# GpSimd's order of small work: the root first, the plain rows later, four scatters behind the root

### Which function is being tuned?

```python
x = x + rwkv(layernorm(x))      # inside: norm, token shift, WKV recurrence, residual, norm, channel mix, residual
x = x + ffn(layernorm(x))       # inside: norm, attention, residual, norm, top-2 of 8 experts, residual

def _layernorm(x, axis=-1, eps=1e-05):
    m = jnp.mean(x, axis=axis, keepdims=True)
    v = jnp.var(x, axis=axis, keepdims=True)
    return (x - m) / jnp.sqrt(v + eps)
# in ffn, for the experts
probs = jax.nn.softmax(xt @ Wg, axis=-1)
wts, idx = jax.lax.top_k(probs, K)
h1 = jax.nn.gelu(jnp.einsum('td,edf->etf', xt, W1) + b1[:, None, :])
ye = jnp.einsum('etf,efd->etd', h1, W2) + b2[:, None, :]
```

### Which lines change?

In the head's norm GpSimd makes only the twice applied root in slot 21; the plain root and the plain rows move into a new step, `head_rows`, behind the token shift of slot 22.5. In the second norm of the tail the plain root moves from slot 19 to the step of slot 31.5 that uses it. The scatters 4 to 7 of elements 0, 2, 4 and 6 move from slot 20 to slot 21, where the steps of a slot run ahead of its scatters, so they come behind the head's root. Nothing is computed that was not before.

```diff
             def head_norm(b):
                 own_h.begin(b)
                 pool.wait_ge(h_stats.sem, h_stats.at(b, 1))
                 rstd_twice(own_h, mvH, rsH).then_inc(h_rstd.sem, 1)
+
+            def head_rows(b):
+                own_h.begin(b, 1)
                 rstd_once(own_h, mvH, rsH)
                 own_h.wait()
                 own_h.end()
...
                 rstd_twice(own_a, mvA, rsA).then_inc(a_rstd.sem, 1)
+
+            def residual_2(b):
+                own_a.begin(b, 4)
                 rstd_once(own_a, mvA, rsA)
+                own_a.wait()
                 own_a.end()
-
-            def residual_2(b):
-                own_a.begin(b, 6)
-                own_a.wait()
                 for c in range(NT):
...
             for b in (0, 2, 4, 6):
                 plan(b + 1, 16, put, b, range(4))
-                plan(b + 1, 20, put, b, range(4, 8), (22,) if b == 6 else ())
+                plan(b + 1, 21, put, b, range(4, 8), (22,) if b == 6 else ())
...
-            HEAD = {21: (head_norm,), 22.5: (head_shift,), 28: (head_sigmoid,)}
+            HEAD = {21: (head_norm,), 22.5: (head_shift, head_rows,), 28: (head_sigmoid,)}
```

### What does the profiler show before the change?

The page is one execution under the profiler, slowest core; times in us unless marked ns, Lnnn a source line. Parts: engine busy times, 40 slices in busy tenths (PEclk is TensorE's granted clock), DMA queues, the critical chain, the costliest instruction groups (busy, mean ns, idle before and its releaser), DMA issues.

```text
span 958.1 us, 16011 instructions
## 1 busy us (share of the span) xinstructions
PE 806.9 (84%) x5376; PEld 509.1 (53%) x5376; DVE 688.9 (72%) x1379; ACT 597.7 (62%) x1016; POOL 417.2 (44%) x496
## 2 busy tenths in 40 slices
PE   2668999788989998889999999998998888798882
PEld 1535454334555654355556555655565554468881
DVE  5468768977897779878977888788876566435533
ACT  2124547554977785638776887688768875475441
POOL 6535332446334436663444453546542233024354
PEclk9775889989999998979999999999999998599997
DMA  6601421990522300015233321153334720112232
GB/s 183 194 11 50 133 77 49 346 314 34 174 91 93 100 23 17 9 37 180 92 103 109 102 95 59 34 188 103 106 100 163 246 83 31 37 50 65 82 91 83
DMA packets 101967, 99.02 MB, mean 103 GB/s; under 512 B 7503, under 2 KB 88830, under 8 KB 101886
## 3 DMA queue, kind: packets, MB, share of 16 engines
q1 hardware_dynamic: 97790, 89.60, 29.5%
q0 software_dynamic: 4096, 8.40, 2.8%
HBM read 59.48 MB, written 38.49 MB: 102 GB/s over the span
## 4 chain that ended last, share of the span: by engine, by line
PE 45%; DVE 21%; ACT 20%; issue 8%; POOL 2%; another core or an unknown queue 2%; DMA 1%; SPq 1%; DVEq 0%; POOLq 0%; ACTq 0%
PE psV L1268 8%; DVE QA L1557 7%; PE psB L1256 7%; ACT PT L1037 6%; PE psY L1347 5%; ACT H L1065 4%; PE psA L1116 4%; PE psA L1184 3%; PE psB L1240 3%; PE psA L1337 3%; ACT L1065 3%; PE psA L1104 2%; PE psA L1169 2%; PE psB L1337 2%; ACT L1037 2%
## 5 line engine op out<-in xcount | busy, mean ns | idle before, releaser
L1557 DVE TENSOR_REDUCE QA<-psB 128x2 f32<-128x1024 f32 x256 | 312.2, 1220 | 123.6 <-PE psB L1240 115.0
L1037 ACT ACTIVATE PT<-psB 128x1024 f32<-128x1024 f32 x256 | 261.9, 1023 | 134.3 <-PE psB L1256 120.9
L1256 PE MATMUL psB<-Q,KT 32*128 32x512 f32 x512 | 133.3, 517 | 36.4 <-ACT PT L1037 23.3
L1240 PE MATMUL psB<-KT,Q 24*128 24x512 f32 x512 | 135.1, 522 | 28.1 <-DVE QA L1557 26.9
L1268 PE MATMUL psV<-PT,VA 128*32 128x512 f32 x1024 | 146.8, 647 | 0.6
L1347 PEld LDWEIGHTS psY<-WB,H 128*128 128x128 f32 x792 | 98.9, 197 | 36.4 <-ACT H L1065 22.8
L1347 PE MATMUL psY<-WB,H 128*128 128x128 f32 x792 | 111.3, 288 | 7.1 <-ACT H L1065 6.0
L857 POOL DMA_INDIRECT YG<-outs,IDX x64 | 64.5, 1007 | 115.1 <-ACT PT L1037 56.2
L1256 PEld LDWEIGHTS psB<-Q,KT 32*128 32x128 f32 x512 | 49.4, 190 | 117.8 <-ACT PT L1037 79.7
L844 POOL DMA_INDIRECT pairs<-ZM,IDX x64 | 65.0, 1016 | 60.0 <-ACT PT L1037 43.3
L1337 PE MATMUL psA<-MX,WB 128*128 128x128 f32 x536 | 72.2, 287 | 16.8 <-ACT H L1065 16.8
(11 more groups left out here) (200 smaller groups left out, 1400.5 us busy)
## 6 DMA issues: line engine op xcount, KB each, us to landing
WB<-w_rows SPq DMA_DIRECT2D x61, 578.0 KB
pairs<-XT SPq DMA_DIRECT2D x2, 5120.0 KB, 18.5
outs<-XT SPq DMA_DIRECT2D x2, 5120.0 KB, 33.5
XT<-pairs SPq DMA_DIRECT2D x99, 64.0 KB
outs<-YT SPq DMA_DIRECT2D x99, 64.0 KB
w_rows<-WB SPq DMA_DIRECT2D x8, 578.0 KB, 3.2
RW<-w_rows SPq DMA_DIRECT2D x8, 578.0 KB
RW<-in_L_attn_x_dram SPq DMA_DIRECT2D x8, 256.0 KB, 2.9
```

Of the source, the lines that this page charges most:

```text
L1037: act.activation(PT[:, (c % 2) * G + j:(c % 2) * G + j + 2, :], psT, ACT.Exp, scale=SCALE).then_inc(t_taken.sem, 1)
L1240: pe.matmul(dst[:, h, :], chunk(Q1[r, g, :], c), KT[r, g, :], start=True, stop=True).then_inc(s_full.sem, 1)
L1256: pe.matmul(psT[:, h, :], chunk(KT[r, g, :], c), Q2[r, g % 2, :], start=True, stop=True).then_inc(t_full.sem, 1)
L1557: dve.tensor_reduce(QA[:, c, g * G + j:g * G + j + 2, RM], plain(b, i), AX_X, ALU.max).then_inc(s_taken.sem, 1)
```

### How long did it take before?

| | before |
|---|---|
| time, median of 3 runs (us) | 970.49 (968.93 to 971.17) |
| time of the profiled execution (us) | 959.78 |
| its span (us) | 958.1 |
| TensorE busy (matmul) | 806.9 (84%) |
| VectorE busy | 688.9 (72%) |
| ScalarE busy | 597.7 (62%) |
| GpSimd busy | 417.2 (44%) |
| chain that ended last | TensorE 45%, VectorE 21%, ScalarE 20%, issue 8%, GpSimd 2%, DMA 1% |

### Faster or slower?

Slower: a run takes 1.2% more time than it did.

The kernel became slower: 978.49 us (median of 10 runs, 973.12 to 981.63) against 966.59 us for the kernel before (10 runs, 959.13 to 971.17). The ratio is 1.0125, with a 95% interval of 1.009 to 1.0161: 12 us, where 3.5 had been forecast.

A forecast was written before the change was run, and what follows sets the result against it. TensorE, VectorE and ScalarE, passing attention blocks to each other, were taken as the bound. Late rows (5 us, a third caught up) against a shift freed by about half a microsecond in two turns: about 3.5 slower, 974.0 us, range 969.8 to 977.5.

The forecast's parts named there:

- The earlier root buys nothing: Head's norm: the root, done at 430.76, is used by VectorE only at 433.74, so having it earlier gains nothing.
- Rows late for TensorE in turns 1, 3 and 5, 5 us in all: Later scatters delay SyncE's row loads; rows arrive 2.5, 0.5 and about 2 us late, stopping TensorE and the attention.
- The head's rows behind the shift fall in idle time and free the shift: Head's rows, moved behind the token shift, cost nothing and free the shift by about half a microsecond in two turns.
- Weights have some 3 us to spare: Weight loads, also in SyncE's queue, have some 3 us of slack, so their delay costs nothing.
- The plain root delays one product by 1.4, inside a slack of about 1.7: Tail's plain root, moved to slot 31.5, delays one product by 1.4 us, within about 1.7 of slack.
- A third should be caught up in idle time: Of the 5 us that late rows cost in three turns, a third is regained in idle time.

### Why was the prediction wrong?

The forecast of a slower kernel was right in direction and off by a factor of 3.4 in size: 3.5 us forecast, 12 measured (978.49 against 966.59 us), above the range of 969.8 to 977.5.

**The main cause.** The scatters that close a group of elements stand behind the head's root, and SyncE, which waits for the last of them, shifts its whole list: rows, weights, the stores of the previous group. The largest single step of the loss came through the stores. In the trace after, the chain of waits runs from the last scatter (641.33) through SyncE's list, the stores (landed at 662.08), the gather, the sigmoid, the plain root and rows and the product to VectorE's scan (673.30). Measured by VectorE's row maxima of the attention, paired with those of the kernel before in order of time, the full change lost 6.4 us between 627 and 674: 2.0 by the late rows, and 3.6 at that scan. Putting the scatters back to slot 20 while the tail's plain root was in its old slot as well took the kernel from 973.72 to 968.52 us (ratios to the kernel before 1.0119, interval 1.0082 to 1.0156, and 1.0031, interval 0.999 to 1.0071); putting them back alone took the full change from 978.49 to 971.82 us (ratios 1.0125 and 1.0085, whose intervals overlap). So they cost some 4 to 7 of the 12 us; what the rest is made of is not settled by the times.

**The earlier root buys nothing: right.** In the kernel before the root was done at 430.76 and used at 433.74, 3 us later, and none of the kernels that have it became faster than the kernel before.

**Rows late for TensorE in turns 1, 3 and 5, 5 us in all: right for turn 5, not steady in the others.** In the trace of the full change the waits were 1.63, 0.47 and 1.91 us, 4.0 together, against 2.5, 0.5 and 2 forecast. The wait of turn 5 returns with 1.90 to 2.00 in all three other kernels that kept the scatters late. The waits of turns 1 and 3 do not return: these three kernels show 0.24, 0.15 and none in turn 1, and none in turn 3. In the kernel with the gathers moved, the same program up to 640 us, TensorE ran at 1.2 GHz (granted clock 0.5) from 244.2 to 247.6, just ahead of the rows of turn 1, and came too late itself to wait for them. The traces of all kernels with the scatters in slot 20 have none of these waits.

**"The head's rows behind the shift fall in idle time and free the shift": the gain did not come.** In turn 5 the shift did begin sooner (0.08 us after its input was ready, 0.49 before), but with these rows alone moved the lag behind the kernel before stayed at 9.3 us there, so nothing was gained. That kernel took 968.52 against 964.33 us, ratio 1.0031 (0.999 to 1.0071): a cost of its own is neither shown nor excluded by the time, and the traces put about 1 us on it in turn 4.

**"Weights have some 3 us to spare", and nothing else follows the rows: the step that failed.** The prediction followed SyncE's queue to the weights and stopped. The next items on it are the stores of the previous group's last tiles. In turn 5 SyncE issued those 5.9 us behind TensorE's first tile transposes (648.68 to 654.57), where it had been 2.5 (635.12 to 637.65). A gather of GpSimd waits for them, and GpSimd works in order: behind the gather stood the sigmoid, now begun 4.4 us after its input was ready, where it had been 0.2, then the plain root and rows and the product EV. The product ended at 673.27, and VectorE's scan waited 3.55 us. With the three gathers moved behind the products and all else as changed, the scan waited 0.19, and the trace lost 3.6 instead of 6.4 us in this stretch. With the gathers in place and only the tail's plain root back, the sigmoid was held for 2.0 us and the scan waited 0.43: the late stores alone used up the slack, so that what the root ahead of the product adds, 1.6 us with its gaps, counts in full in the 3.55. A late transfer was priced by its first consumer; it had a second one.

**"The plain root delays one product by 1.4, inside a slack of about 1.7": wrong.** In the turn that begins near 360 the product came 2.0 us later against the work around it: 1.56 from the root and the gaps beside it, and 0.45 because the plain rows now took 4.13 instead of 3.68. That was more than the slack, so the scan waited 0.18. Worse, it then ran 2.10 instead of 1.52, as it now began 0.06 us behind the start of a GpSimd product. The trace prices this at about 0.85 us in each turn; the whole time does not confirm that amount (the root alone moved: 965.25 against 966.18 us, interval up to 3.7 slower; the root back while the scatters stayed late: 4.8 us by the medians, 0.6 by the ratios). So this part's mechanism is shown and its price in the whole time stays open, between nothing and some 5 us.

**"A third should be caught up in idle time": wrong.** At the four scan passages between 248 and 627 nothing of the 0.85 was taken back before the next one. TensorE, VectorE and ScalarE hand blocks to each other in order, and at these places the delay of one stayed.

**TensorE's clock was left out.** In the full change three stretches of 1.2 GHz lie between 370 and 408, where before had one: of the 5.4 us lost between the row maxima at 359 and 403 of before, 4.3 came in three steps inside these stretches (0.8, 2.0 and 1.5). Windows of 4 us after, with the granted clock in the column behind the five engines:

```profile
368.00:372.00 4.00, 3.22 (x20) 1.44 (x20) 3.26 (x3) 2.02 (x2) 3.19 (x3) 0.82 0.11 33
372.00:376.00 4.00, 3.91 (x20) 1.77 (x20) 3.23 (x7) 2.09 (x3) 0.00 (x0) 0.50 0.00 0
```

At 0.50 (1.2 GHz) the group of eight products with V at 370.87 took 1.94 us instead of 1.07. This loss is not steady, though. By 433 the full change had lost 5.7 us since 359, and the kernel with the gathers moved, which is the same program up to 640 us, only 0.6; the kernel in which only the head's rows were moved lost 3.5 us and got 3.3 of them back. So these microseconds of the one trace can't be put down to the change.

### What carries over to other kernels?

Before putting work ahead of a transfer, follow the transfer's waiter to the end of its own list: everything behind it in that queue moves too, and each item has consumers that may sit in an in-order engine, ahead of something urgent. A wait of an off-path engine is harmless only up to the slack of the next urgent item behind it; here GpSimd waited for the same stores before and after, and held for 2.0 us, the sigmoid cost VectorE 0.43; held for 4.4 us, and with the plain root behind it, 3.55. A slack between two dependent steps on VectorE and GpSimd must be read together with what else runs beside them, since an operation pushed beside another one may last longer, and which of the two it is depends on which began first. And before a step in one trace is put down to a change, look for it in a second trace of the same schedule: here two of them differed by 5 us.

### What did the runs show of the hardware?

VectorE's scan of 128x512 took 1.22 us at the shortest and 2.10 where it began right behind the start of a GpSimd tensor product; its median moved from 1.55 to 2.10 when the product came about 2 us later. The second GpSimd product behind it (L762, L765 after) went from 1.09 to 1.88 us in the same turns. The order mattered: where the scan began 0.40 us ahead of a product, the scan took 1.52 and the product 2.19; where it began 0.06 us behind one that took 1.08, the scan took 2.10 and the next product 1.89, and the operation that had taken 2.19 took 1.27. The Trainium skill, "SBUF — State Buffer", section "Who interferes with whom", says that a VectorE instruction with two SBUF inputs contends with a GpSimd instruction that reads SBUF; both engines' durations here agree with it.

Executions of one program on one core spread by over 1% (959 to 971 us for the kernel before in its first ten runs). The traces show two places where lags come and go with TensorE's granted clock: the first 250 us, at whose end the kernels lie 8 us apart without regard to their edits, and the stretch from 359 to 465, where two traces of the same schedule moved 6.1 us against each other.
